# Layer 0 of a graph network: gathering plain rows of 64 floats, with the norm summed on TensorE

**Profile.** One profiled execution on the slowest core, in us unless ns is written; L12 is line 12 of the kernel. 1 busy time (PEld: TensorE's weight loads), 2 busy tenths in 40 slices (PEclk: granted clock), 3 DMA queues, 4 the chain that ended last, 5 costly groups with the idle time before them and its releaser, 6 DMA issues. The chain is left out here.

```text
span 13844.6 us, 171907 instructions
## 1 busy us (share of the span) xinstructions
PE 7380.7 (53%) x38142; PEld 6048.6 (44%) x38142; DVE 6270.3 (45%) x18525; ACT 2390.4 (17%) x6618; POOL 9308.3 (67%) x8457
## 2 busy tenths in 40 slices
PE   3655555555555555336666644111112728888886
PEld 2444444444444444236666642111111425555553
DVE  5744444444444444225555542222223835555552
ACT  0011111111111111001111110000000614444442
POOL 0288888888888888457777751777775027777774
PEclk9999999999999999955565655555555959999996
DMA  1133333333333333243333321333333916666663
GB/s 57 22 58 57 59 57 59 57 59 57 58 58 57 59 57 59 32 108 99 99 100 99 101 65 61 93 92 91 93 92 104 314 51 174 177 181 174 179 177 81
DMA packets 1540429, 1290.96 MB, mean 93 GB/s; under 512 B 922639, under 2 KB 1117156, under 8 KB 1537966
## 3 DMA queue, kind: packets, MB, share of 16 engines
q1 hardware_dynamic: 943742, 728.42, 18.9%
q0 software_dynamic: 451200, 297.17, 15.7%
q10 hardware_dynamic: 145440, 264.83, 5.2%
HBM read 762.72 MB, written 526.79 MB: 93 GB/s over the span
## 5 line engine op out<-in xcount | busy, mean ns | idle before, releaser
L655 POOL DMA_INDIRECT agg_part<-sums,row x1616 | 2533.4, 1568 | 1078.3 <-ACT rec L502 586.5
L547 PE MATMUL picks<-hist_now,pick 104*128 104x64 f32 x3232 | 1091.5, 441 | 1994.0 <-ACT hist_now L507 1953.1
L1933 POOL DMA_INDIRECT l_q<-node_wide,l_idx x1616 | 1682.8, 1041 | 548.8 <-issue 459.7
L1003 POOL DMA_INDIRECT l_q<-normed_rows,l_idx x1616 | 1641.4, 1016 | 575.8 <-issue 492.1
L658 POOL DMA_INDIRECT records<-rec,place x1616 | 1577.7, 976 | 492.6 <-issue 492.6
L1484 POOL DMA_INDIRECT l_q<-node_rows,l_idx x1616 | 1524.7, 943 | 508.9 <-issue 492.2
L547 PEld LDWEIGHTS picks<-hist_now,pick 104*128 104x128 f32 x3232 | 829.4, 317 | 2180.9 <-ACT hist_now L507 2161.8
L1505 PE MATMUL l_qt<-ident,l_q 128*128 128x128 f32 x808 | 225.4, 435 | 1622.3 <-DMA l_q<-node_rows,l_idx 1622.3
L614 DVE CUSTOM_DVE_ANT_0 junk<-picks,shot_lo 128x64 f32<-128x64 f32 x1616 | 265.8, 221 | 1563.6 <-PE picks L547 1563.6
L1551 DVE TENSOR_TENSOR_SCAN l_a<-l_marks,l_a,l_vt 128x512 f32<-128x512 bf16 x202 | 258.5, 1280 | 1446.8 <-PE l_qt L1505 1446.8
L1505 PEld LDWEIGHTS l_qt<-ident,l_q 128*128 128x128 f32 x808 | 144.7, 217 | 1703.1 <-DMA l_q<-node_rows,l_idx 1703.1
(11 more groups left out here) (345 smaller groups left out, 17753.0 us busy)
## 6 DMA issues: line engine op xcount, KB each, us to landing
src_wide<-row_zeros SPq DMA_DIRECT2D x404, 256.0 KB
l_vr<-src_rows SPq DMA_DIRECT2D x404, 256.0 KB, 3.3
l_vr<-src_wide SPq DMA_DIRECT2D x404, 256.0 KB
seg_wide<-l_ob ACTq DMA_DIRECT2D x404, 256.0 KB
src_rows<-row_zeros SPq DMA_DIRECT2D x404, 128.0 KB
l_marks<-same_as_before SPq DMA_DIRECT2D x404, 128.0 KB, 3.1
seg_rows<-l_ob ACTq DMA_DIRECT2D x202, 256.0 KB, 2.1
u_dram<-l_u ACTq DMA_DIRECT2D x202, 256.0 KB, 2.8
```

The lines of the kernel that those rows point to most:

```text
L547: t.matmul(picks[:, k * LO:(k + 1) * LO], pick[s][:, k * P:(k + 1) * P], table[k % 2][:, :], start=True, stop=True).then_inc(S["picked"], 1)
L655: nc.gpsimd.indirect_dma_start(c.agg_parts[n], bass.IndirectOffsetOnAxis(row[s][:, k:k + 1], 0), sums[s][:, k, :], None, compute_op=ALU.ad ...
L1003: nc.gpsimd.indirect_dma_start(q[g.s][:, k, h * (D + 1):(h + 1) * (D + 1)], None, c.normed_rows[h], bass.IndirectOffsetOnAxis(idx[g.s // 2 ...
L1933: nc.gpsimd.indirect_dma_start(q[g.s][:, k, :], None, c.node_wide, bass.IndirectOffsetOnAxis(idx[g.s // 2][:, g.s2 * T + k:g.s2 * T + k + ...
```

**Old kernel.**

| | us |
|---|---|
| median of 3 runs | 13815.9 (13810.68 to 13832.82) |
| profiled execution: time / span | 13846.36 / 13844.6 |
| GpSimd busy in the span | 9308.3 (67%) |
| VectorE busy in the span | 6270.3 (45%) |
| TensorE matmuls busy in the span | 7380.7 (53%) |
| layer 0's gathers, first to last start | 6028.3 to 8160.9 |
| in 6040 to 8160 (2120.00): GpSimd / TensorE / VectorE / ScalarE busy | 1630.90 / 1426.13 / 1117.86 / 390.37 |

**Task.**

```python
Wh = h @ W + b
Wr, Wc = Wh[row], Wh[col]
dot = jnp.sum(Wr * Wc, axis=-1)
nr = jnp.sqrt(jnp.sum(Wr * Wr, axis=-1))
nc = jnp.sqrt(jnp.sum(Wc * Wc, axis=-1))
sim = dot / jnp.maximum(nr * nc, EPS)
sim_pos, sim_neg = jax.nn.relu(sim), -jax.nn.relu(-sim)
base = adj_v * sc * (row != col)
prop_pos = segment_sum((base * sim_pos)[:, None] * Wc, row)
prop_neg = segment_sum((base * sim_neg)[:, None] * Wc, row)
return scale * (coeff[0] * prop_pos + coeff[1] * prop_neg + coeff[2] * Wh)
```

**Patch.** The gathers fetch rows of 64 floats from one plain table, `node_rows`, into smaller `q` buffers; `normed_tables` is replaced by `keep_rows`, one store of `wh`. ScalarE also squares `qt` into `b2`, TensorE sums `b2` as a third set of four matmuls, the root is taken of 16 columns in place of 8, and `weigh` multiplies the two roots. A `q` buffer is free again after its transposes, no longer after `weigh`, and `prod` waits for both of ScalarE's readings of `qt`.

```diff
--- before.py
+++ after.py
@@ -959,12 +959,12 @@
             return [sb(f"{name}{s}", shape, dt) for s in range(n)]
 
         idx = many(2, "idx", [P, 2, 2 * T], I32)
-        q = many(4, "q", [P, T, 2 * (D + 1)])
+        q = many(4, "q", [P, T, 2 * D])
         vr = many(4, "vr", [P, T, 2 * D])
         marks = many(4, "marks", [P, UE])
-        rt = many(2, "rt", [P, T * 2])
+        rt = many(2, "rt", [P, 2 * T * 2])
         wide, ob = many(2, "wide", [P, T, 2, D]), many(2, "ob", [P, UE])
-        a, a2, b, prod, seg = (many(2, n, [P, UE]) for n in ("a", "a2", "b", "prod", "seg"))
+        a, a2, b, b2, prod, seg = (many(2, n, [P, UE]) for n in ("a", "a2", "b", "b2", "prod", "seg"))
         den, rcp, sim, pos, mix = (sb(n, [P, T * 2]) for n in ("den", "rcp", "sim", "pos", "mix"))
         msg = sb("msg", [P, UE])
         halves = sb("halves", [P, 2])
@@ -996,12 +996,12 @@
             def body(g):
                 pool.wait_ge(S["staged"], g.q2 + 1)
                 if g.late(4):
-                    pool.wait_ge(S["weights_made"], g.n - 3)
+                    pool.wait_ge(S["t_up"], g.n - 3)
                 waited(pool, S["pool_waited"])
                 for h in range(2):
                     for k in range(T):
                         nc.gpsimd.indirect_dma_start(
-                            q[g.s][:, k, h * (D + 1):(h + 1) * (D + 1)], None, c.normed_rows[h],
+                            q[g.s][:, k, h * D:(h + 1) * D], None, c.node_rows,
                             bass.IndirectOffsetOnAxis(idx[g.s // 2][:, h, g.s2 * T + k:g.s2 * T + k + 1], 0))\
                             .then_inc(S[f"gathered{g.s}"], 16)
 
@@ -1019,7 +1019,7 @@
                 if g.late(2):
                     pe.wait_ge(S["prodded"], g.n - 1)
                 for k in range(T):
-                    t.transpose(by_tile(qt[g.s2][:, :])[:, k, :], q[g.s][:, k, 1:1 + 2 * D], c.ident[:, :])
+                    t.transpose(by_tile(qt[g.s2][:, :])[:, k, :], q[g.s][:, k, :], c.ident[:, :])
                 for k in range(T):
                     mm = t.transpose(by_tile(vt[g.s2][:, :])[:, k, :], vr[g.s][:, k, :], c.ident[:, :])
                 mm.then_inc(S["t_up"], 1)
@@ -1028,7 +1028,7 @@
 
                 pe.wait_ge(S["squared"], g.n + 1)
                 pe.wait_ge(S["prodded"], g.n + 1)
-                for n, rows in enumerate((a2, prod)):
+                for n, rows in enumerate((b2, a2, prod)):
                     for k in range(T):
                         at = (n * T + k) * 2
                         mm = t.matmul(sums_ps[g.s2][:, at:at + 2], by_tile(rows[g.s2][:, :])[:, k, :], halves[:, :],
@@ -1085,16 +1085,17 @@
                 if g.late(2):
                     act.wait_ge(S["weighted"], g.n - 1)
                 a_.copy(b[g.s2][:, :], qt[g.s2][:, :]).then_inc(S["b_kept"], 1)
-                act.wait_ge(S["filled"], g.n + 1)
                 if g.late(2):
                     act.wait_ge(S["sums_up"], g.n - 1)
+                a_.activation(b2[g.s2][:, :], qt[g.s2][:, :], ACT.Square).then_inc(S["b_kept"], 1)
+                act.wait_ge(S["filled"], g.n + 1)
                 a_.activation(a2[g.s2][:, :], a[g.s2][:, :], ACT.Square).then_inc(S["squared"], 1)
 
             def roots(g):
                 act.wait_ge(S["sums_up"], g.n + 1)
                 if g.late(2):
                     act.wait_ge(S["weights_made"], g.n - 1)
-                a_.activation(rt[g.s2][:, :], sums_ps[g.s2][:, 0:T * 2], ACT.Sqrt).then_inc(S["rooted"], 1)
+                a_.activation(rt[g.s2][:, :], sums_ps[g.s2][:, 0:T * 4], ACT.Sqrt).then_inc(S["rooted"], 1)
 
             def give(g):
                 act.wait_ge(S["out_up"], g.n + 1)
@@ -1159,7 +1160,7 @@
 
             def multiply(g):
                 dve.wait_ge(S["filled"], g.n + 1)
-                dve.wait_ge(S["b_kept"], g.n + 1)
+                dve.wait_ge(S["b_kept"], 2 * g.n + 2)
                 if g.late(2):
                     dve.wait_ge(S["sums_up"], g.n - 1)
                 v.tensor_tensor(prod[g.s2][:, :], a[g.s2][:, :], qt[g.s2][:, :], ALU.mult).then_inc(S["prodded"], 1)
@@ -1171,12 +1172,10 @@
                     dve.wait_ge(S["weights_made"], g.n)
                 if g.late(2):
                     dve.wait_ge(S["weights_up"], g.n - 1)
-                st.run(v.tensor_tensor(den[:, :].rearrange("p (k h) -> p k h", h=2),
-                                       rt[g.s2][:, :].rearrange("p (k h) -> p k h", h=2),
-                                       q[g.s][:, :, 0:2 * (D + 1):2 * D + 1], ALU.mult))
+                st.run(v.tensor_tensor(den[:, :], rt[g.s2][:, 0:T * 2], rt[g.s2][:, T * 2:T * 4], ALU.mult))
                 st.run(v.tensor_scalar(den[:, :], den[:, :], COS_EPS, None, ALU.max))
                 st.run(v.reciprocal(rcp[:, :], den[:, :]))
-                st.run(v.tensor_tensor(sim[:, :], rcp[:, :], sums_ps[g.s2][:, T * 2:T * 4], ALU.mult))
+                st.run(v.tensor_tensor(sim[:, :], rcp[:, :], sums_ps[g.s2][:, T * 4:T * 6], ALU.mult))
 
                 st.run(v.tensor_scalar(pos[:, :], sim[:, :], 0.0, mixes[:, 3:4], ALU.max, ALU.mult))
                 st.run(v.scalar_tensor_tensor(mix[:, :], sim[:, :], mixes[:, 1:2], pos[:, :], ALU.mult, ALU.add))
@@ -1214,36 +1213,15 @@
             gather_up(quad(HU - 1))
 
 
-def normed_tables(c, wh):
+def keep_rows(c, wh):
 
     nc = c.nc
-    made, rooted, out = (c.sem(n) for n in ("norms_made", "norms_rooted", "normed_out"))
-    with ExitStack() as local:
-        full = local.enter_context(nc.sbuf_tensor("normed", [P, NJ, D + 2], F32))
-        sq = local.enter_context(nc.sbuf_tensor("squares", [P, NJ, D], F32))
-        total = local.enter_context(nc.sbuf_tensor("square_sum", [P, NJ], F32))
-        block = local.enter_context(nc.Block())
-
-        @block.vector
-        def _(dve):
-            st = Steps(dve, made)
-            st.run(nc.vector.tensor_tensor(sq[:, :, :], wh[:, :, :], wh[:, :, :], ALU.mult))
-            st.run(nc.vector.tensor_reduce(total[:, :], sq[:, :, :], AX_X, ALU.add))
-
-        @block.scalar
-        def _(act):
-            nc.scalar.copy(full[:, :, 1:1 + D], wh[:, :, :])
-            act.wait_ge(made, 2)
-            nc.scalar.activation(full[:, :, 0], total[:, :], ACT.Sqrt)
-            nc.scalar.activation(full[:, :, D + 1], total[:, :], ACT.Sqrt).then_inc(rooted, 1)
-
+    out = c.sem("rows_out")
+    with nc.Block() as block:
         @block.sync
         def _(sp):
-            sp.wait_ge(rooted, 1)
-            for h in range(2):
-                sp.dma_start(c.normed_rows[h].rearrange("(p j) d -> p j d", p=P), full[:, :, h:h + D + 1])\
-                    .then_inc(out, 16)
-            sp.wait_ge(out, 32)
+            sp.dma_start(c.node_rows.rearrange("(p j) d -> p j d", p=P), wh[:, :, :]).then_inc(out, 16)
+            sp.wait_ge(out, 16)
 
 
 def layer0(c, w, b, coeff, scale):
@@ -1288,7 +1266,7 @@
                 a.activation(t[:, 3:4], t[:, 3:4], ACT.Exp, scale=-1.0).then_inc(acts, 1)
                 act.wait_ge(acts, 3)
                 a.activation(t[:, 3:4], t[:, 3:4], ACT.Ln, bias=c.ones[:, 0:1]).then_inc(acts, 1)
-        normed_tables(c, wh)
+        keep_rows(c, wh)
         place_rows(c, wh[:, :, :], D, None, c.src_rows, zero[:, :])
         with ExitStack() as edges:
             coupling = edges.enter_context(nc.sbuf_tensor("coupling", [P, (UNITS + 2) * T], F32))
@@ -2194,7 +2172,6 @@
         c.records = scratch("records", [EP, RW])
         c.start_dram = scratch("start_dram", [NP])
         c.count_dram = scratch("count_dram", [NP])
-        c.normed_rows = [scratch(f"normed_rows{h}", [NP, D + 1]) for h in range(2)]
         c.node_rows = scratch("node_rows", [NP, D])
         c.node_wide = scratch("node_wide", [NP, HID])
         c.seg_rows = scratch("seg_rows", [EP, D])
```

**After the run.** New time over old: 0.9957, so close to no change.

The changed kernel takes 13761.49 us (median of 5 runs, 13753.44 to 13771.0) where the one before takes 13820.22 (5 runs, 13810.68 to 13832.82): a ratio of 0.9957, 95% interval 0.9943 to 0.9972, or 58.7 us less by the medians. The profiled executions lie further apart (spans of 13759.7 and 13844.6 us): the profiled execution of before was 26 us slower than its kernel's median. The two traces alone would give the change too much.

A forecast was written before the change was run, and what follows sets the result against it. The prediction took GpSimd's gathers to set the pace in layer 0's edge loop, 10.56 us a group. From 13816 us it took 40 for the preparation and 25 for gathers missed by the wide multiplication: 13751 us, range 13670 to 13800.

The forecast's parts named there:

- The preparation: Ahead of layer 0's edge loop: of 52.8 us, 30 to 45 go, say 40; one contiguous store stays at 8 to 22 us.
- TensorE's third sum: In layer 0's edge loop: eight instructions, about 2.0 us a group, added; 8.9 us still fits into 10.56, pace stays with GpSimd.
- The rival: Edge loop: TensorE's sums and the weigh form one chain, 11.9 us a group, giving 14046 us; slower by over 0.2%: 0.07.
- The row's length: Layer 0's gathers: 1016 ns against layer 2's 943 with 64-float rows; the difference was not credited to the shorter row.
- The step that failed: Edge loop: wide multiplication moves 2.0 us against the gathers; missing their starts saves up to 0.3 us a group, 60 us; 25 counted.

**Why the prediction was right in its sum, and wrong in one of its terms.**

The main cause of the measured gain is the preparation ahead of the edge loop. Before, ScalarE's copy, VectorE's squares and sums and two stores in 260-byte pieces took 52.8 us, with GpSimd and TensorE waiting; one contiguous store with what follows takes 6.5 us. That is 46.3 of the 58.7 us between the medians. With the tables made again, unread, and the loop as changed, the kernel came back to 1.0011 of the time before (0.9997 to 1.0024), while the changed kernel on the same chip stood at 0.9971 (0.9961 to 0.9982).

- The preparation. I had 40 us go, at most 45. The term was right and a little small: I gave the remaining store 8 to 22 us by its bytes, and it took 5.8 (5758.59 to the next stage's first weight load at 5764.40).
- TensorE's third sum. I had it fit beside the gathers: 8.9 us of work a turn inside 10.56, `wide` ready 11.3 us after the turn begins and needed at about 13. In the turn that begins at 7004.78, TensorE works 9.05 us, the `wide` made from its sums ends at 7016.25, 11.5 us after that, and TensorE first loads it at 7017.81, 13.0 us after. The rival, a chain of TensorE's work and VectorE's weigh steps (from the sums to `wide`) at 8.9 + 3.0 = 11.9 us a turn, didn't come about: TensorE still waits 1.59 us a turn for gathers, and with its third sum left out of the changed kernel the loop without its held time was 2016.4 us as with it (2016.5). The rival was also priced too high: from the end of the sums to the end of `wide` lie 2.4 us (7013.83 to 7016.25) and not 3.0, and TensorE's next transposes begin meanwhile, at 7015.42. The sum isn't wholly free, though: behind the last gather, the end of the loop grew from 26.1 to 29.6 us, a cost that I put at nothing.
- The row's length. I didn't credit it for GpSimd's time. Take the time for which gathers were held by VectorE out of the loop, and 2016.4 us are left with rows of 65 floats before, 2016.5 with rows of 64. (Two other executions with 65 have 2018.4 and 2018.2; there layer 2's untouched gathers take 2018.3 and 2018.4 us from first to last start, and 2015.9 to 2016.4 in the other six.) The row may still matter for the phase: from the start of a turn's last gather to TensorE's first transpose the mean was 3.79 to 3.81 us in the three executions with rows of 65 floats and 3.58 to 3.73 in the five executions with 64, which moves the scan against the gathers. That this is what lowers the scan's share (99.3 us in the changed kernel with the old rows put back, 72.1 to 87.5 with the new ones) was not isolated.
- The step that failed: "If it then misses their starts, up to 0.3 us a group, 60 us, is saved; I count 25." The multiplication that writes `wide` did miss the starts, in every turn: the time for which it held gathers, 41.5 us before and not 60, became none. But I counted one holder where there were two, and read the long gathers of the whole loop from one that met `wide`. The scan into `seg` held gathers for 74.7 us already before, and since GpSimd's gathers, TensorE's turn and the scan run on one after another, freeing the gathers from one moves them against the other. In the kernel before, with one operand of the multiplication in PSUM and nothing else changed, its 41.5 us vanished and the scan's share rose to 98.2 us; the time fell by only 0.12% (-0.04% to 0.28%).

What the loop gives in a typical run stays open. The traces have it 44 and 30 us shorter than the one profiled execution of before, which took 26 us more than its kernel's median. By the times, 58.7 - 46.3 = 12 us are left in the first timing; in the later one, 0.29% is 40 us, less than the preparation's 46. The kernel with the unread tables is 0.11% slower than before, 15 us, of which its kept plain store explains 6. So the loop's net share comes out between some 12 us of gain and 9 us of loss, and the intervals of the times take in zero in each case. Two things blur it further: the old preparation itself took 52.8, 54.9 and 55.8 us in the three executions that gather from its tables, and the time from the last gather to the end of the program varied by 24 us over the eight executions. That my 13751 us came out 10 us from the 13761 measured is in part luck: by the first timing's medians the preparation was priced 6 us too low, the loop 13 us too high, and the sum started from 13816 where five runs have 13820.

That the gathers are held by these two operations is shown from both ends. The multiplication is told above: with one operand in PSUM it held none. With the messages of the changed kernel kept in PSUM, so that the scan reads one operand there, the scan holds no gather either, the gathers average 953 ns and the kernel takes 13718.07 us, 0.9908 of before (0.989 to 0.9927). The Trainium skill, "SBUF — State Buffer", section "Who interferes with whom", says that a VectorE instruction with two SBUF inputs contends with a GpSimd instruction that reads SBUF, and one with at most one SBUF input, outside its two-port modes, doesn't. The traces agree: a gather that met the multiplication took 1.26 us with both inputs in SBUF and 0.94 with one in PSUM. The same section tells of a probe in which `tensor_tensor` didn't stall a DMA; here, in the kernel before, it held 197 gathers, whose indices lie in SBUF, and the measurement decides.

**What to carry to other kernels.**

Where GpSimd's issue of indirect DMAs sets the pace, list which VectorE operations with both inputs in SBUF run meanwhile, all of them, before pricing a shift of one: moving or removing one shifted the gathers into the other here. Taking one operand from PSUM removed the hold, while the operation itself got no faster (0.69 and 1.28 us as before). A preparation of 53 us that GpSimd and TensorE wait for is easy to overlook beside a loop of 2100 us, and was here worth more than the whole change to the loop.

**What was not expected of the hardware.**

- The loop's time less the held time is the same, 2016.2 to 2018.4 us, in eight executions of seven kernels, whatever TensorE, ScalarE or the row length do.
- A gather is held only if the operation runs at a certain moment shortly after the gather's start. Over the eight executions 1741 gathers were held by operations with both inputs in SBUF: each operation had started at least 0.10 us before the gather and ran for at least 0.21 us beyond its start, and the gather ended 0.75 to 0.83 us after it. No gather for which both was so went free. In the changed kernel one that started 0.26 us ahead of the wide multiplication took 0.94 us although it overlapped it for 0.68 us.
- Two executions of the same changed kernel differ by 14.2 us in the time held after the scan (72.1 and 86.3), which is the 14.0 us between their loops (2088.6 and 2102.6). Their spans differ by 12.1 us (13759.7 and 13771.8), so that the held time can move the kernel from run to run; two executions don't show how much of its spread comes from there.
